# A fused MoE-conditioned block: another layout for the first half's attention (banks, q and k, sums, row maximum)

### What does this kernel compute?

```python
# conditioning layer on x (32, 32, 128) and cond (32, 64): 8 experts and a shared block, top 2
y = sum of the chosen experts' (leaky(x @ w_gate) * (x @ w_up)) @ w_down, weighted, + the shared block
# feed-forward layer on y, 16 heads of 8 channels, sequence and batch of 32
hn = layernorm(y, ln1_w, ln1_b)
q, k, v = split(hn @ in_proj_w.T + in_proj_b)
scores = einsum("sbnd,tbnd->bnst", q, k) / sqrt(8), -inf where t > s
attn = einsum("bnst,tbnd->sbnd", softmax(scores), v) @ out_proj_w.T + out_proj_b
x1 = y + attn
hn2 = layernorm(x1, ln2_w, ln2_b)
gates = top 2 of softmax(hn2 @ router_w.T) over 8 experts
out = x + x1 + sum_e gates_e * gelu(hn2 @ w1[e]) @ w2[e]
```

### What does the change do?

In the first half each of the four head sets has its own bank for scores, shift, transpose and values. The row maximum goes into an fp32r tile, and a product with minus the unit matrix adds its negative to the scores in PSUM, where ScalarE reads them for the exponential. In both halves q and k are one plain fp32 product each instead of three fp32r products, and four columns of ones beside each set's values give the softmax sums, so that the separate sums are gone and `attend` works by set. VectorE copies two of the first half's four transposes out. The order of the engines' programs changes with it: the first half's `block_down(1, 0)` comes behind the values, 3 keep-warm products stand where 12 stood, `ffn_first` puts the router's logits between the first feed-forward products, and `norm_T(2)` comes later.

```diff
...
-        b_s = [[b_s0, b_s1], [b_h0, b_h1]]
-        b_tr = [b_t, b_w]
-        b_ov = [b_o, b_y]
-        b_h = ([b_s0, b_s1] * E, [b_h0, b_h1, b_s0, b_s1] * (E // 2))
+        b_s = [b_s0, b_s1]
+        b_k, b_q, b_v = [b_s0, b_y], [b_s1, b_h0], [b_t, b_w]
+        b_sc = [[b_s0, b_s1, b_h0, b_h1], [b_h0, b_h1, b_h0, b_h1]]
+        b_pv = [[b_s0, b_s1, b_h0, b_h1], [b_y, b_y, b_w, b_w]]
+        b_aT, b_pr = [b_o, b_h0], [b_t, b_h1]
+        b_n = [[b_t, b_w], [b_o, b_w]]
+        b_h = ([b_s0, b_s1, b_h0, b_h1] + [b_s0, b_s1] * (E - 2), [b_h0, b_h1, b_s0, b_s1] * (E // 2))
...
-        b_wc = [b_w, b_t, b_w, b_t] + [b_w, b_h0, b_w, b_h0]
+        b_wc = [b_w, b_t, b_w, b_t] + [b_w, b_o, b_w, b_o]
...
-            def soft_sum(c, r):
...
-                pool.tensor_tensor(psum[:, :, r], f[:, :, :, 0], f[:, :, :, 1], ALU.add).then_inc(pool_sum, 1)
...
             def soft_exp(c, r):
-                act.wait_ge(dve_dif, RT * c + r + 1)
-                nc.scalar.activation(prob[:, r], prob[:, r], ACT.Exp, scale=HD ** -0.5).then_inc(act_exp, 1)
+                act.wait_ge(*((pe_shift, r + 1) if c == 0 else (dve_dif, r + 1)))
+                nc.scalar.activation(prob[:, r], b_sc[0][r][:] if c == 0 else prob[:, r], ACT.Exp,
+                                     scale=HD ** -0.5).then_inc(act_exp, 1)
             def prob_T(c, r):
                 act.wait_ge(pe_pT, RT * c + r + 1)
                 if c:
                     act.wait_ge(pe_pv, r + 1)
-                nc.scalar.copy(probT[:, r], b_tr[c][:]).then_inc(act_pT, 1)
+                nc.scalar.copy(probT[:, r], b_sc[c][r][:]).then_inc(act_pT, 1)
...
+            def row_max(r):
+                dve.wait_ge(pe_s, r + 1)
+                dve.tensor_reduce(mx_r[:, r], b_sc[0][r][:].rearrange("p (q t) -> p q t", t=SEQ), AX_X,
+                                  ALU.max).then_inc(dve_mx, 1)
+            def prob_T(r):
+                dve.wait_ge(pe_pT, r + 1)
+                dve.tensor_copy(probT[:, r], b_sc[0][r][:]).then_inc(dve_pT, 1)
             def soft_max(c, r):
                 dve.wait_ge(pe_s, RT * c + r + 1)
-                s = b_s[c][r % 2][:].rearrange("p (q t) -> p q t", t=SEQ)
+                s = b_sc[c][r][:].rearrange("p (q t) -> p q t", t=SEQ)
                 link(dve.tensor_reduce(mx[:, r], s, AX_X, ALU.max))
                 if c:
                     dve.wait_ge(pe_pT, RT * (c - 1) + r + 1)
-                    dve.wait_ge(*((pool_sum, r + 1) if r < POOL_SUMS else (dve_sum, r - POOL_SUMS + 1)))
                 dve.tensor_tensor(prob[:, r].rearrange("p (q t) -> p q t", t=SEQ), s,
                                   mx[:, r].unsqueeze(2).broadcast_to([P, GROUPS * HG, SEQ]),
                                   ALU.subtract).then_inc(dve_dif, 1)
-            def last_sum(c):
-                for r in range(POOL_SUMS, RT):
-                    dve.wait_ge(act_exp, RT * c + r + 1)
-                    dve.tensor_reduce(psum[:, :, r], prob[:, r].rearrange("p (g h t) -> p g h t", g=GROUPS, h=HG),
-                                      AX_X, ALU.add).then_inc(dve_sum, 1)
-            def attend(c):
-                dve.wait_ge(pool_sum, POOL_SUMS * (c + 1))
-                dve.wait_ge(dve_sum, (RT - POOL_SUMS) * (c + 1))
-                link(dve.reciprocal(rsum[:], psum[:].rearrange("p g r h -> p (g r h)")))
-                dve.wait_ge(pe_pv, RT * (c + 1))
+            def attend(c, r):
+                at = 0 if c == 0 else (r % 2) * GROUPS * VW
+                dve.wait_ge(pe_pv, RT * c + (r + 1 if c == 0 else r // 2 * 2 + 2))
                 if c:
                     dve.wait_ge(pe_aT, c)
-                dve.tensor_tensor(att.rearrange("p g (n d) -> p (g n) d", d=HD),
-                                  b_ov[c][:].rearrange("p (q d) -> p q d", d=HD),
-                                  rsum[:].unsqueeze(2).broadcast_to([P, GROUPS * HEADS, HD]),
+                o = b_pv[c][r][:, at:at + GROUPS * VW].rearrange("p (g v) -> p g v", v=VW)
+                link(dve.reciprocal(rsum[:, r], o[:, :, HG * HD:VW]))
+                dve.tensor_tensor(att[:, :, r * HG * HD:(r + 1) * HG * HD].rearrange("p g (h d) -> p g h d", d=HD),
+                                  o[:, :, 0:HG * HD].rearrange("p g (h d) -> p g h d", d=HD),
+                                  rsum[:, r].unsqueeze(3).broadcast_to([P, GROUPS, HG, HD]),
                                   ALU.mult).then_inc(dve_att, 1)
             def residual(c):
...
-            dve.wait_ge(act_proj, 1)
-            dve.tensor_copy(qkT_h[:], projT[:, 0:2]).then_inc(dve_qk, 1)
-            dve.wait_ge(dve_qk, 1)
-            dve.tensor_tensor(qkT_l[:], projT[:, 0:2], qkT_h[:].bitcast(F32), ALU.subtract).then_inc(dve_qk, 1)
...
-            norm_split(0)
+            mids(1, 0)
+            k_copy(0)
             gate_up(1, 4)
-            k_copy(0)
-            mids(1, 0)
             mids(1, 1)
-            soft_max(0, 0)
-            soft_max(0, 1)
+            row_max(0)
+            row_max(1)
             mids(1, 2)
+            row_max(2)
+            row_max(3)
+            prob_T(0)
+            prob_T(1)
+            attend(0, 0)
+            attend(0, 1)
             mids(1, 3)
-            soft_max(0, 2)
-            soft_max(0, 3)
-            last_sum(0)
-            attend(0)
+            attend(0, 2)
+            attend(0, 3)
             residual(0)
             norm_stats(1)
             norm_rsqrt(1)
             norm_apply(1)
             norm_stats(2)
-            norm_split(1)
-            norm_seed(2)
+            norm_split(0)
             route_max(2)
+            norm_rsqrt(2)
+            norm_apply(2)
...
-            def qk_high(c):
-                pe.wait_ge(dve_qk, 2)
-                pe.wait_ge(act_hh, NORMS.index((0, c)) + 1)
-                pe.wait_ge(dve_gu, (CB + 4, 2 * CB)[c])
-                if c:
-                    pe.wait_ge(dve_mid, 2 * ROUTED)
-                for n in (1, 0):
-                    pe.matmul(b_s[c][n][:], qkT_h[:, n], hT_h[:], start=True, stop=False)
-                    pe.matmul(b_s[c][n][:], qkT_l[:, n], hT_h[:], start=False, stop=False)
-            def qk_low(c):
-                pe.wait_ge(dve_hl, NORMS.index((0, c)) + 1)
-                pe.matmul(b_s[c][1][:], qkT_h[:, 1], hT_l[:], start=False, stop=True).then_inc(pe_k, 1)
-                pe.matmul(b_s[c][0][:], qkT_h[:, 0], hT_l[:], start=False, stop=True).then_inc(pe_q, 1)
+            def key(c):
+                pe.wait_ge(act_hT, NORMS.index((0, c)) + 1)
+                pe.wait_ge(*((dve_gu, CB + 3), (act_y, 2))[c])
+                pe.matmul(b_k[c][:], projT[:, 1], hT[:, 0], start=True, stop=True).then_inc(pe_k, 1)
+            def query(c):
+                pe.wait_ge(*((dve_gu, CB + 4), (act_gel, 3))[c])
+                pe.matmul(b_q[c][:], projT[:, 0], hT[:, 0], start=True, stop=True).then_inc(pe_q, 1)
...
             def scores(c, pair):
+                banks = b_sc[c][2 * pair:2 * pair + 2]
                 if pair == 0:
+                    pe.wait_ge(act_q, c + 1)
+                    pe.wait_ge(dve_kx, c + 1)
                     pe.wait_ge(act_qk, c + 1)
-                    pe.wait_ge(dve_kx, c + 1)
+                    if c:
+                        pe.wait_ge(act_gel, 4)
+                elif c:
+                    pe.wait_ge(dve_dif, 2)
                 else:
-                    pe.wait_ge(dve_dif, RT * c + 2)
-                for dst in b_s[c]:
+                    pe.wait_ge(act_g, 2 * CB - 1)
+                    pe.wait_ge(dve_gu, 2 * CB)
+                for dst in banks:
...
+            def shift(r):
+                if r == 0:
+                    pe.wait_ge(dve_const, CONSTS)
+                pe.wait_ge(dve_mx, r + 1)
+                pe.matmul(b_sc[0][r][:], minus_r[:], mx_r[:, r].unsqueeze(2).broadcast_to([P, GROUPS * HG, SEQ]),
+                          start=False, stop=True, skip_group_check=True).then_inc(pe_shift, 1)
             def prob_T(c, r):
                 pe.wait_ge(act_exp, RT * c + r + 1)
-                if r == 0:
-                    pe.wait_ge(act_v, c + 1)
-                else:
-                    pe.wait_ge(act_pT, RT * c + r)
-                for g in range(GROUPS):
-                    ins = pe.transpose(b_tr[c][:, g * P:(g + 1) * P], prob[:, r, g * P:(g + 1) * P], ident[:])
+                if c:
+                    pe.wait_ge(*((dve_dif, 3 + r) if r < 2 else (act_pT, r + 1)))
+                for g in range(GROUPS):
+                    ins = pe.transpose(b_sc[c][r][:, g * P:(g + 1) * P], prob[:, r, g * P:(g + 1) * P], ident[:])
                 ins.then_inc(pe_pT, 1)
             def values(c, r):
-                pe.wait_ge(act_pT, RT * c + r + 1)
+                pe.wait_ge(*((dve_pT, r + 1) if c == 0 and r < 2 else (act_pT, RT * c + r - 1)))
                 pe.wait_ge(pool_vx, RT * c + r + 1)
-                if r == 0:
-                    pe.wait_ge(*((act_g, HALVES * CB), (act_y, 2))[c])
-                w = HG * HD
```

(171 more changed lines are left out.)

80 lines of the change are left out of this document (28 added, 52 removed).

### What does the profiler show before the change?

One profiled execution on the slowest core, in us unless ns is written; L12 is line 12 of the kernel. 1 busy time (PEld: TensorE's weight loads), 2 busy tenths in 40 slices (PEclk: granted clock), 3 DMA queues, 4 the chain that ended last, 5 costly groups with the idle time before them and its releaser, 6 DMA issues.

```text
span 142.3 us, 3577 instructions
## 1 busy us (share of the span) xinstructions
PE 123.5 (87%) x1437; PEld 102.6 (72%) x1437; DVE 80.3 (56%) x294; ACT 63.9 (45%) x112; POOL 42.8 (30%) x57
## 2 busy tenths in 40 slices
PE   5899999999749598967899969999986999999940
PEld 4588798877337478935598838978975899999940
DVE  3479589867580841685617598813185917433360
ACT  1773515868161134534369083872336344433300
POOL 6400000033998700030893918200003392000000
PEclk9999999999955559999699999999999999999999
DMA  3959750000000000000000000000000030000002
GB/s 100 243 126 258 235 155 2 0 2 5 0 5 0 5 0 5 0 0 0 2 0 5 7 0 5 0 5 0 5 0 0 0 74 0 7 0 0 0 14 60
DMA packets 7678, 4.70 MB, mean 33 GB/s; under 512 B 2519, under 2 KB 7150, under 8 KB 7662
## 3 DMA queue, kind: packets, MB, share of 16 engines
q1 hardware_dynamic: 7030, 4.20, 11.0%
q10 hardware_dynamic: 632, 0.28, 0.7%
HBM read 3.95 MB, written 0.52 MB: 31 GB/s over the span
## 4 chain that ended last, share of the span: by engine, by line
PE 74%; DVE 12%; ACT 4%; issue 3%; DMA 2%; ACTq 1%; DVEq 0%
PE b_t L1128 9%; PE b_o L1128 9%; PE b_y L972 6%; PE b_s L894 4%; PE b_s L898 4%; PE b_s L895 4%; PE b_h L894 3%; PE b_h L898 3%; PE b_h L895 3%; PE b_t L1061 3%; PE b_s L1048 2%; DVE mx L735 2%; DMA grows<-in_L_cond_wt 2%; ACT hn L396 2%; PE b_h L1048 2%
## 5 line engine op out<-in xcount | busy, mean ns | idle before, releaser
L476 ACT ACTIVATE p<-b_s 128x512 f32<-128x512 f32 x24 | 14.1, 597 | 16.9 <-PE b_s L898 15.8
L1128 PEld LDWEIGHTS b_o<-w_s,p 128*128 128x128 f32 x128 | 15.4, 192 | 0.7 <-issue 0.2
L1128 PE MATMUL b_o<-w_s,p 128*128 128x128 f32 x128 | 15.7, 276 | 0.0
L1128 PE MATMUL b_t<-w_s,p 128*128 128x128 f32 x116 | 14.3, 276 | 0.0
L1128 PEld LDWEIGHTS b_t<-w_s,p 128*128 128x128 f32 x116 | 13.9, 192 | 0.6 <-DVE x_tok L780 0.2
L296 POOL TENSOR_TENSOR expo<-euler,rt 128x32 f32<-128x32 f32 x2 | 10.9, 5447 | 8.1 <-DVE rt L621 8.1
L341 POOL TENSOR_TENSOR w_l<-w_s,w_h 128x512 fp32r<-128x512 f32 x4 | 5.1, 1280 | 25.7 <-DVE hn L713 22.9
L780 DVE SCALAR_TENSOR_TENSOR x_tok<-b_o,gates,x_tok 128x128 f32<-128x128 f32 x32 | 9.0, 344 | 5.4 <-PE b_o L1128 5.2
L336 POOL TENSOR_TENSOR x_tok<-x_tok 128x512 f32<-128x512 f32 x2 | 2.6, 1276 | 31.0 <-DVE hn L713 31.0
L894 PE MATMUL b_s<-h_h,w_h 128*128 128x512 f32 x24 | 11.2, 465 | 0.2 <-issue 0.2
L313 POOL TENSOR_TENSOR vx<-vc,vmask 128x512 f32<-128x512 f32 x8 | 9.9, 1267 | 4.0 <-ACT vc L452 4.0
(11 more groups left out here) (250 smaller groups left out, 270.9 us busy)
## 6 DMA issues: line engine op xcount, KB each, us to landing
w_s<-in_L_ffn_w SPq DMA_DIRECT2D x1, 1024.0 KB, 7.2
x_tok<-in_x SPq DMA_DIRECT2D x6, 64.0 KB, 2.7
out<-x_tok SPq DMA_DIRECT2D x6, 64.0 KB
wgate<-in_L_cond_w_gate SPq DMA_DIRECT2D x1, 256.0 KB, 3.3
wup<-in_L_cond_w_up SPq DMA_DIRECT2D x1, 256.0 KB, 3.9
wdown<-in_L_cond_w_down SPq DMA_DIRECT2D x1, 256.0 KB, 3.7
proj<-in_L_ffn_in_proj_w SPq DMA_DIRECT2D x1, 192.0 KB, 2.4
x_tok<-in_x ACTq DMA_DIRECT2D x2, 64.0 KB, 2.3
```

The source lines that it names most:

```text
L476: nc.scalar.activation(p[:, k % RING], b_h[c][i][:], ACT.Gelu).then_inc(act_gel, 1)
L1128: return pe.matmul(dst, p[:, (FB * c + i) % RING, g * P:(g + 1) * P], w2_s[:, i], start=first, stop=(u == 1), skip_group_check=True)
```

### How long did it take before?

| | us |
|---|---|
| timed, median of two runs | 144.14 (143.31 to 144.97) |
| profiled execution, its own time | 144.0 |
| span of the profiled execution | 142.3 |
| TensorE busy | 123.5 (87%) |
| VectorE busy | 80.3 (56%) |
| ScalarE busy | 63.9 (45%) |
| GpSimd busy | 42.8 (30%) |

### What was predicted before the run?

TensorE, busy 87% of the span, was taken to carry most of the chain of waits, with the softmax around the first half's attention. Gains of 3 + 1.5 + 0.2 = 4.7 us gave 139.5 us, range 135.5 to 143.

### What happened to the run time?

New time over old: 0.9555, so faster.

| | before | changed |
|---|---|---|
| timed, median (lowest to highest), us | 145.62 (143.29 to 148.86), 10 runs | 139.49 (136.06 to 143.31), 11 runs |
| profiled execution, own time / span, us | 144.0 / 142.3 | 137.91 / 135.9 |
| TensorE / VectorE busy, us | 123.5 / 80.3 | 118.6 / 75.1 |
| ScalarE / GpSimd busy, us | 63.9 / 42.8 | 61.5 / 35.7 |
| mean granted clock | 0.939 | 0.983 |

The ratio of the times is 0.9555, with a 95% interval from 0.9469 to 0.9641: faster, by 4.5%. It compares only the executions of each kernel that lie within some 1.5% of its fastest (means of 143.8 and 137.4 us), because the others are slower without a difference in the program.

The account below looks back on a forecast made before the run.

Parts of the forecast that it names:

- The term for the attention, 3 us: First half's attention, from TensorE's idle time at 39.0 us to the residual add at 57.9 us: 3 us saved.
- eat nearly all of the gain: First half's attention: TensorE's own work grows, so at half clock it would take nearly all the time saved there.
- the early return of the clock: First half's attention: with the clock back sooner, some 5 us go; 3 us was taken.
- The subtraction as a product: First half's softmax: subtractions leave VectorE, each becoming one product of 0.23 us at full clock; four add 1 to 2 us.
- What lies behind, 1.5 us: After the first half's attention: first feed-forward products no longer wait at norm_T(2); 1.5 of 2.7 us (1.4 wait, 1.3 half clock).
- The second half, expected at 0.2 us of gain: Second half: the scores' wait of 1.3 us is worth half, mostly given back by plain q and k; 0.2 us remains.
- The strongest way to the other side: Half clock through the denser attention stretch, second fall in the norm's gap from fewer keep-warm products: 146 us; slower given 0.07.

### Why was the prediction right?

It said 139.5 us and faster by over 2%; 139.49 us was measured (before 145.62; ratio 0.9555, interval 0.9469 to 0.9641). That the two figures agree to 0.01 us is luck: the prediction took its gain of 4.7 us off 144.14 us, the median of two executions, and off the 145.62 us of ten it gives 140.9. The gain itself was 6.1 us by the medians and 6.4 us in the traces, and it is made of terms whose errors went opposite ways.

**The main cause: TensorE has other work while a softmax is on its way.** The stretch from the first norm's output to the first half's residual add went from 29.8 to 24.3 us, 5.5 of the 6.4 us. Two things make it up, and runs separate them. First the clock. Before, behind idle gaps of TensorE, it was at half from about 39.7 to 53.3 us; in the changed kernel it was at half for 3.3 us. With the idle gaps of the kernel before merely filled by 17 products with unused results, the clock stayed full, and the stretch fell to 53.83 - 28.13 = 25.7 us. The time fell from 146.36 to 140.94 us by the medians, and by 3.0 us against the fastest execution of the kernel before. With the changed kernel's order two executions without a fall took 22.5 us (the changed kernel itself) and 22.4 us (a kernel that differs from it only behind this stretch). So half clock cost 4.1 us before and 1.8 us in the changed trace: 2.3 us of the 5.5. The other 3.2 us (25.7 against 22.5 us) are the layout and the order at full clock. With the two score pairs put one behind the other again the stretch took 27.9 us; with nine fillers in the waits of that kernel 25.3 us at full clock, 2.8 us above 22.5. The parts do not simply add up to 3.2: 1.3 us of the traces' gain lie ahead of the first scores, where `block_down(1, 0)` went out of the way, to be done later in the stretch, and q and k no longer pass through splits, and the changed kernel stands idle for 1.6 to 2.1 us in `values_up`, with no releaser in the profile, where the old one had such a stop of 0.6 us, in the scores. What plain q and k, the sums as columns and the copies on VectorE give by themselves, no run shows.

**The term for the attention, 3 us, was mis-sized: it measured 5.5.** The step that failed is that TensorE's own work there, having grown, would at half clock "eat nearly all of the gain". The half clock was taken as a property of the stretch, when it follows the gaps: the trace of before showed TensorE idle for 1.3 us where the clock fell, and busy for 0.56 of 2.2 us in the middle of the slow stretch. The prediction named the early return of the clock as worth some 5 us and then took the middle of both cases. What the changed stretch would take at half clock throughout, no run shows. The Trainium skill, page "TensorE: Matmul & The Clock Gate", section "What's actually happening", says that activity releases the throttle. By that rule the clock should come back once TensorE is kept at work, and the traces agree, with 0.50 for 3.3 us of which 3.25 were busy, and with the subtraction put back on VectorE for 6.6 us of which 6.46 were busy.

**The subtraction as a product** was counted among what shortens the chain. With the subtraction put back on VectorE in the changed kernel the stretch took 24.26 us against 24.34, although the clock was at half for 6.6 us instead of 3.3. It bought nothing there.

**What lies behind, 1.5 us:** moving `norm_T(2)`, the transposes of the second half's first norm, was expected to save part of a 1.4 us wait and of a fall of the clock that cost 1.3 us. The wait was misread: the 1.4 us are those of `norm_T(1)` at 62.86 us, which the change leaves in place (1.6 us in the changed kernel); `norm_T(2)` had waited 0.5 us. So 1.8 us were to be had and not 2.7. From the residual add to the second half's keys the traces differ by 1.7 us, nearly all of it, and that the 1.5 us came close is luck in part. The mechanism is shown: with that norm put back in the changed kernel the same stretch took 3.7 us more, with a wait of 2.4 us and the clock at 0.57 for 4 us. In all eight traces, with the norm in either place, `norm_T(2)` came 7.2 to 7.6 us after `norm_T(1)`; the place decides what TensorE has to do meanwhile. What the old place costs is no fixed sum: in the kernel before with its gaps filled this stretch took 19.5 us instead of 17.7, with a wait of 1.1 us and a longer fall of the clock, which took 1.8 of the 4.1 us back.

**The second half, expected at 0.2 us of gain,** gave back 0.8 us (0.27 up to its residual add, 0.50 behind it). Plain q and k cost 0.86 us each against 0.69, as priced, and the scores' wait went. What was missed: `ffn_first` puts four products ahead of the router's logits, where before they came first, and in the second half the router is on the chain: from the residual add to the logits' copy took 105.62 - 96.12 = 9.50 us against 8.78. No run puts that order back alone. In the first half the same order helped, from the split of the norm to the logits 1.38 us against 2.21.

**The strongest way to the other side** was half clock through the whole denser stretch and a new fall in the norm's gap behind fewer keep-warm products. Neither came: with 3 products for 12 and 1.6 us idle from 55.8 to 57.4 us the clock held. Such a fall did come elsewhere, around the wait for the last norm: in a second traced execution of the changed kernel the clock was at 0.50 from 103 to 105 us, and the logits' copy came 11.1 us after the residual add instead of 9.5. All six traces taken with the experiments have this fall, that of the filled kernel before among them (10.2 us instead of 8.8), and the two traces from which the 6.4 us are read do not.

What stays open: what TensorE waits for in `values_up`. It is idle for 1.6 to 2.1 us there in all six traces of kernels with the changed layout, with the same ten products left, and the profile shows no releaser; no run took it away. In each of them a transfer of 16 KB on the queue that the profile calls "instruction" ended 0.2 to 0.9 us before the stop began, but such transfers also come elsewhere without one, so this is no more than a hint.

### What carries over to other kernels?

Where a stretch shows half clock, look for the idle gaps in front of it and inside it before pricing the work at that clock: a denser order saves the gaps and the clock too, here 3.2 and 2.3 us. A cheap test is to put products with unused results into the gaps of the unchanged kernel, which alone took 5.4 of 146.4 us off here by the medians (3.0 us against the fastest execution), and 4.1 us off the stretch. Then follow the lead to the end: in the traced execution it was lost again at the next waits. When logits are moved behind other products for the sake of one half, look at the half where they are on the chain.

### What did the runs show of the hardware?

- The same program met the fall of the clock in one execution and not in another: after an idle stretch of 2.0 us (clock at half for 3.3 us, stretch 24.3 us), and not after 1.7 us (22.5 us) or, in the kernel that differs only later, 1.6 us (22.4 us). Other kernels fell some time after 1.7 us of idle time, one of them directly (at 44 us) and one 9 us later, after 7.07 us busy in 9.20. The Trainium skill, page "TensorE: Matmul & The Clock Gate", section "What's actually happening", says that the number of slow products varies from run to run of one kernel; the traces agree, and the difference is 1.8 us of 24.3.
- An execution that misses one fall need not be the shorter one. The changed kernel's two profiled executions had the first residual add at 52.46 and 52.47 us: the second gained 1.8 us in the attention stretch without the fall, but its stretch had started 1.8 us later (29.95 against 28.12 us). Its span was 137.5 against 135.9 us, because its clock fell at the last norm.
- What lies ahead of the first norm's output varies more than any fall costs. It took 28.1 to 33.0 us in the eight traces, at a granted clock of 1.00; in the kernels with the changed layout the program up to there is the same, and it took 28.12, 28.68, 29.95, 32.02, 32.05 and 32.97 us. Why, no run shows. A stretch between two events of one trace is free of this, the time of a single execution is not.
